# A decoder layer on one core: the attention drain in another order, row normalization on ScalarE, sums beside the shared expert, one expert number read per tile

## Chip, cores and metric

One NeuronCore of a Trainium2 chip runs the whole kernel in one launch. The metric is the device time of an execution in microseconds (us). The times of before are three runs, with a median of 1157.37 us.

## What is computed

The input x is 64 sequences of 64 rows of 128 numbers, 4096 tokens in all; ctx has the same shape. Everything is float32. Cut to what matters:

```python
x = layernorm(x + mixer(x))            # gated convolution, selective scan
# cross attention, 16 heads of 64
lat = layernorm(x) * g_l + b_l
c   = layernorm(ctx) * g_m + b_m
q   = lat @ Wq
k,v = split(concat([c, lat], 1) @ Wkv)
a   = softmax(q k^T / 8) v
x   = layernorm(x + a @ Wout)
# mixture of experts: 32 experts, width 128, the best 4 per token
s   = softmax(x @ router_w.T + router_bias)
w4, e4 = top_k(s, 4);  w4 = w4 / sum(w4)
y   = sum_j w4[j] * (silu(x @ gate_w[e4[j]].T) * (x @ up_w[e4[j]].T)) @ down_w[e4[j]].T
y  += (silu(x @ sgate_w.T) * (x @ sup_w.T)) @ sdown_w.T        # shared expert, width 512
out = layernorm(x + y)
```

## The kernel before, in words

Tokens lie on the 128 partitions, in 32 tiles of 128 tokens. Three phases follow each other. A setup phase transposes weights, splitting those that need float32 accuracy in two parts (_hi and _lo). The mixer phase makes the first residual and normalization. back_phase does the rest, and all of the change lies in it. Every engine has its own written-out program there, in a fixed order, and the engines meet by semaphores: `wait_ge` stops an engine until a count is reached, `then_inc` raises it.

**Attention.** There are AS = 16 steps of 4 sequences each, and a step has 8 units (half of the heads of one sequence). The function `steady` runs a software pipeline: at step k the rows of sequence group k + 2 are normalized (role "prep"), group k + 1 gets its keys and queries ("front"), group k is attended ("core"), and group k − 1 is finished ("tail"): residual, layer norm, x2 written to `xall`, router logits, the four best experts (`route_x` L805, `route_l` L814, and on VectorE `route_lo`, `route_add`, `route_top`, `route_hot`, L1244 to L1273). Steps −2 to 1 and 8 to 16 are written out, 2 to 7 are a loop. The row normalization of "prep" runs on POOL: rstd by a power (L1198), then four operations (row − mean) * rstd of 128x128 (`kvn`, L1201), times a gain (L1204), plus a shift (`kvtok`, L1213). POOL also makes `pnorm`, the probabilities times 1/sum (L1185), one for each unit, on which TensorE's transposes wait. Step 16 has only the tail of the last group in it; then come the products of the shared expert for tiles 0 to 7.

**Sorting tokens by expert.** It is done in two halves (g = 0, 1) of 16 tiles. TensorE counts with a product against ones (`rank_all` L826) and makes the ranks with a triangular matrix (`rank_low` L831). VectorE copies the count (L1289), scans it (L1293), makes each expert's first tile (L1297 to L1305), the number of the expert of every tile (`experts_of` L1309 to L1313) and the place of every row (L1317, L1320). For each of a token's four choices a product `hit` (L1326) and a reduction `slotf` (L1328) give the row to write, and a cast gives `rows` (L1333). POOL then sends every tile's rows four times by indirect DMA to `xs_rows` (`scatter` L548). Half 0 does this in attention steps 9 to 11, and its 64 scatters go out in steps 11 to 16, between the pnorm products; half 1 does it in the drain.

**Drain.** It is what stands between the last unit of attention and the first product of an expert. TensorE's order there is: the tail of step 16 with `turn(0)`, `hidden(0, 0)`, `hidden(0, 1)`, `route_x(17)`, `hidden(0, 2)`, `hidden(0, 3)`, `route_l(17)`, `turn(1)`, `hidden(1, 0)`, `down(0)`, `hidden(1, 1)`, `rank_all(1)`, `rank_low(1)`, `hidden(1, 2)`, `hidden(1, 3)`, the turning of the expert numbers (L1009) and `down(1)`. `turn(q)` (L921) transposes 4 tiles, `hidden(q, c)` (L932) makes gate and up of the shared expert for one of four parts of its width with six products, `down(q)` (L946) closes four tiles with 16 products. ScalarE (`sgs` L1098) and VectorE (`sx_lo` L1438, `hsT` L1445, `sh` L1452) serve them.

**Experts.** 2 x 96 tiles of 128 sorted rows are done in NS = 12 steps of TS = 16 tiles. SP loads four tiles (`xj`) at a time and stores four results (`yj`). For a tile TensorE transposes the rows (L972), multiplies by gate and up (L978), transposes the product (L983) and multiplies by down (L989), in a pipeline over four neighbouring tiles. Which expert's weights are taken is a number in a register of TensorE's queue, loaded from `eid` in SBUF. Before each step one instruction loads the numbers of the whole step, 19 of them (L960; 2 for the step ahead of the first, 17 for step 11, one after it):

```python
first, count = (0, 2) if before else (k * TS - 1, TS + 3)
_, ids = nc.values_load_multi_w_load_instructions(
    eid[0:1, bass.ds(first + 1, count)], engines=[mybir.EngineType.PE], ...)
```

`expert_steps` writes out steps −1, 0, 11 and 12 for TensorE and loops over 1 to 10.

**Tail.** POOL gathers the four result rows of every token by indirect DMA (`gather` L554), tiles 0 to 15 during the experts' second half and 16 to 31 after them. VectorE adds each with its weight (`weigh` L1458, the "sums"), 16 operations for four tiles. After the experts TensorE makes the shared expert for tiles 8 to 31, in quarters q = 2 to 7 of four tiles. The sums of tiles 12 to 15 stand at q = 4, the moments of tiles 0 to 15 at q = 5 and 6. Behind q = 7 come, on VectorE alone, the last normalization of 16 tiles (L1524) and then, pair by pair, sums, moments and normalization of tiles 16 to 31.

## Time and profile before

| what | value |
|---|---|
| runs | 1155.81, 1157.37, 1160.32 us; median 1157.37 |
| profiled execution | 1158.61 us, its span 1156.8 us |
| mean granted TensorE clock | 0.931 |
| instructions in the trace | 21420 |
| busy: TensorE, VectorE | 956.7 us, 731.1 us |
| busy: ScalarE, POOL | 627.3 us, 567.2 us |

The span goes from the first to the last instruction; the 1.8 us between it and the profiled time lie around it. Busy time is the time in which an engine works on instructions. Waits, register operations and reads into registers are not counted in it; they belong to an engine's queue, written PEldq and the like in the rows. A time in square brackets behind a row is the idle time ahead of it, with what ended it; "issue" means that the engine waited for nothing that the profile shows. The granted clock is a share of 2.4 GHz.

### The profile page before, as it was taken

The page shows a single profiled execution, that of the slowest core. Times are in us where ns is not written, and L with a number is a line of the kernel's source. Part 1 is how long each engine was busy: PE and PEld are TensorE (multiplying, and loading weights), DVE is VectorE, ACT ScalarE, POOL GpSimd, SP SyncE. Part 2 cuts the span into 40 slices and gives each one's busy share as a digit, 9 for nine tenths or more (in the row PEclk, how much of TensorE's full clock was granted, in tenths as well). Part 3 has the DMA queues.
Part 4 walks back from the last instruction along what each step waited for, and adds up shares of the span by engine and source line. Part 5 has one row for each costly group of instructions (what it writes and reads, how often), then busy time and mean ns, then how long its engine had stood idle before and what let it go on. Part 6 is the DMA issues. An engine that isn't in the chain of part 4 may idle for free.

```text
span 1156.8 us, 21420 instructions
## 1 busy us (share of the span) xinstructions
PE 956.7 (83%) x5853; PEld 779.0 (67%) x5856; DVE 731.1 (63%) x1921; ACT 627.3 (54%) x2109; POOL 567.2 (49%) x601
## 2 busy tenths in 40 slices
PE   4538988754999999999999899998688898899960
PEld 4325655433888888888887777786577787777860
DVE  2336877841667777777778777776553444475558
ACT  3425555401766766666665666665245676675220
POOL 0012223224554445445554677755667705772774
PEclk9779999975999999999999999999878999999995
DMA  4590000004000000000000000004135545662232
GB/s 151 183 380 19 9 9 1 1 2 144 9 8 5 10 10 9 9 9 9 10 11 1 27 28 15 19 18 135 63 109 160 175 133 157 170 179 75 52 83 70
DMA packets 88359, 77.08 MB, mean 67 GB/s; under 512 B 8640, under 2 KB 78944, under 8 KB 87392
## 3 DMA queue, kind: packets, MB, share of 16 engines
q1 hardware_dynamic: 80096, 59.43, 17.0%
q0 software_dynamic: 8192, 16.79, 5.2%
q8 instruction: 34, 0.56, 0.2%
q14 instruction: 37, 0.30, 0.1%
HBM read 38.44 MB, written 35.65 MB: 64 GB/s over the span
## 4 chain that ended last, share of the span: by engine, by line
PE 53%; DVE 11%; issue 6%; ACT 4%; POOL 3%; another core or an unknown queue 0%; DVEq 0%; DMA 0%; SPq 0%; ACTq 0%; POOLq 0%
PE a_O L978 8%; PE a_Q L879 7%; PE a_O L854 7%; PE a_S L846 6%; PE a_N L909 5%; PE a_T L887 4%; PE a_T L951 2%; PE a_S L972 2%; PE a_X L989 2%; PE a_N L989 2%; DVE sh L1458 2%; ACT probs L1060 2%; PE a_O L943 2%; DVE nmx L1374 1%; PE a_S L943 1%
## 5 line engine op out<-in xcount | busy, mean ns | idle before, releaser
L1060 ACT ACTIVATE probs<-a_S,nmx 128x128 f32<-128x128 f32 x512 | 181.0, 366 | 172.0 <-DVE nmx L1374 171.7
L1185 POOL TENSOR_TENSOR pnorm<-probs,rec 128x512 f32<-128x512 f32 x128 | 133.1, 1040 | 217.3 <-DVE rec L1424 216.8
L554 POOL DMA_INDIRECT got<-y_rows,rows x128 | 125.5, 981 | 93.3 <-DMA y_rows<-yj 55.0
L879 PE MATMUL a_Q<-lat_hi,m_parts 128*128 128x256 f32 x512 | 148.1, 352 | 9.7 <-DVE lat_lo L1364 6.0
L548 POOL DMA_INDIRECT xs_rows<-xall,rows x128 | 125.2, 978 | 45.0 <-issue 34.4
L854 PE MATMUL a_O<-pT,kvtok 128*128 128x512 f32 x256 | 133.0, 601 | 12.3 <-DVE pT L1406 12.2
L846 PE MATMUL a_S<-kvT,qT 128*128 128x128 f32 x1024 | 135.9, 276 | 0.1
L846 PEld LDWEIGHTS a_S<-kvT,qT 128*128 128x128 f32 x1024 | 126.4, 193 | 0.0
L1406 DVE COPY pT<-a_T 128x512 f32<-128x512 f32 x128 | 88.2, 689 | 60.5 <-PE a_T L887 59.6
L909 PE MATMUL a_N<-oT_hi,n_parts 128*128 128x256 f32 x512 | 122.7, 303 | 1.7 <-DVE oT_lo L1380 1.7
L978 PE MATMUL a_O<-wgu,xjT 128*128 x384 | 122.9, 403 | 0.3 <-ACT xjT L1106 0.3
L1374 DVE TENSOR_REDUCE nmx<-a_S 128x4 f32<-128x512 f32 x128 | 87.5, 683 | 54.5 <-PE a_S L846 54.0
L879 PEld LDWEIGHTS a_Q<-lat_hi,m_parts 128*128 128x128 f32 x512 | 90.5, 195 | 38.7 <-issue 19.9
L1060 ACT ACTIVATION_READ_ACCUMULATOR probs<-a_S,nmx 128x1 f32 x512 | 103.9, 203 | 0.0
L909 PEld LDWEIGHTS a_N<-oT_hi,n_parts 128*128 128x128 f32 x512 | 87.8, 189 | 3.3 <-DVE oT_lo L1380 3.1
L1380 DVE TENSOR_TENSOR oT_lo<-a_O,oT_hi 128x512 fp32r<-128x512 f32 x128 | 87.2, 681 | 0.5
L1066 ACT ACTIVATE qT<-a_Q 128x512 f32<-128x512 f32 x128 | 77.8, 608 | 9.2 <-PE a_Q L879 9.2
L887 PE MATMUL a_T<-ident,pnorm 128*128 128x128 f32 x512 | 77.7, 274 | 5.6 <-POOL pnorm L1185 5.4
L1075 ACT ACTIVATE oT_hi<-a_O 128x512 fp32r<-128x512 f32 x128 | 78.9, 616 | 4.7 <-PE a_O L854 4.7
L879 PE MATMUL a_Q<-lat_lo,m_parts 128*128 128x256 f32 x256 | 73.4, 287 | 0.0
L972 PE MATMUL a_S<-ident,xj 128*128 128x128 f32 x192 | 54.3, 284 | 22.2 <-issue 22.2
L909 PE MATMUL a_N<-oT_lo,n_parts 128*128 128x256 f32 x256 | 72.1, 282 | 0.0
(267 smaller groups left out, 2191.2 us busy)
## 6 DMA issues: line engine op xcount, KB each, us to landing
xs_rows<-zero_rows SPq DMA_DIRECT2D x24, 512.0 KB, 5.4
xj<-xs_rows SPq DMA_DIRECT2D x48, 256.0 KB, 3.8
y_rows<-yj SPq DMA_DIRECT2D x48, 256.0 KB, 2.6
xin<-in_x_dram SPq DMA_DIRECT2D x8, 256.0 KB, 2.8
raw<-in_ctx_dram SPq DMA_DIRECT2D x32, 64.0 KB, 2.3
raw<-xall SPq DMA_DIRECT2D x32, 64.0 KB, 2.1
wgu<-in_L_ffn_gate_w_dram SPq DMA_DIRECT2D x2, 1024.0 KB, 7.7
wgu<-in_L_ffn_up_w_dram SPq DMA_DIRECT2D x2, 1024.0 KB, 10.7
```

The costliest lines, as they stand in the source:

```text
L548: pl.indirect_dma_start(xs_rows[g][:, :], bass.IndirectOffsetOnAxis(ap=rows[:, k, i:i + 1], axis=0), xall[:, i, :], None).then_inc(s_sc[g] ...
L554: pl.indirect_dma_start(got[:, i % GT * TOPK + k, :], None, y_rows[:, :], bass.IndirectOffsetOnAxis(ap=rows[:, k, i:i + 1], axis=0)).then_ ...
L846: last = pe.matmul(psS[u % 2][:, c * P:c * P + P], qT[g][:, b, 2 * c:2 * c + 2, :].rearrange("p h q -> p (h q)"), kvT[p2][:, b * P:b * P + ...
L854: pe.matmul(psO[u % 2][:, :], kvtok[p2][:, u % AB, :], pt[u % 2][:, :], start=True, stop=True).then_inc(s_O, 1)
L879: last = pe.matmul(psQ[:, j * AT:j * AT + AT], l, r, start=(m == 0), stop=(m == 2))
L887: last = pe.transpose(psT[:, c * P:c * P + P], pn[u % 2][:, c, :], t["ident"][:, :])
L909: last = pe.matmul(psN[:, 0:AT], l, r, start=(hd + j == 0 and m == 0), stop=(hd + j == HEADS - 1 and m == 2))
L978: pe.matmul(eG[u % 2][:, 0:2 * P], xT[u % 2][:, :], dyn(wgu, e), start=True, stop=True).then_inc(s_g, 1)
L1060: act.activation(pr[u % 2][:, c, :], psS[u % 2][:, c * P:c * P + P], ACT.Exp, bias=nmx[u % 2][:, c:c + 1], accum_out=sm[u % 2][:, c:c + 1] ...
L1185: pl.tensor_tensor(pn[u % 2][:, :, :], pr[u % 2][:, :, :], rec[u % 2][:, :].rearrange("p (c o) -> p c o", o=1).broadcast_to([P, 4, P]), AL ...
L1374: dve.tensor_reduce(nmx[u % 2][:, :], psS[u % 2][:, :].rearrange("p (c m) -> p c m", m=P), AX.X, ALU.max, negate=True).then_inc(s_mx, 1)
L1406: dve.tensor_copy(pt[u % 2][:, :], psT[:, :]).then_inc(s_ptc, 1)
```

## The change

- The drain of attention is written out and `steady` ends with step 15. Routing of the last but one pair of tiles and its residual stand in it by hand, the transposed residual goes to another bank, `route_l(17)` comes ahead of `hidden(0, 3)`, `rank_all(1)` and `rank_low(1)` come ahead of `hidden(1, 1)` and `down(0)`. VectorE does count, scan, starts, places, the rows of choice 0 and the expert numbers ahead of `hidden(1, 0)`; the rows of choices 1 to 3 of half 1 move into expert step 0.
- Scatters go out choice by choice instead of tile by tile. `hit` of half 0 is made by POOL (`meet`, step 10), `hit` has two buffers, and `rows` is written for each choice by itself. In steps 11 to 15 POOL sends 12 scatters a step instead of 9.
- `kvn` is made by ScalarE as Identity with scale rstd and bias −mean * rstd; POOL makes the bias with two 128x4 operations more.
- TensorE reads 4 expert numbers at the head of a step and then one for each tile, behind the product with gate and up.
- Sums of tiles 12 to 15 come at q = 2, moments at q = 4 and 5, sums of tiles 16 to 19 at q = 6 and 7; the last sets are three tiles and one. `c_st` lies on the memory of `wd`.

```diff
-    i, k = FIRST[g] + j // TOPK, j % TOPK
+    i, k = FIRST[g] + j % GT, j // GT
...
+SETS = [(4 * g, 4) for g in range(GT // 4)] + [(GT + 2 * p, 2) for p in range(6)] + [(28, 3), (31, 1)]
...
-        return i // 4 * 16 + k * 4 + i % 4 + 1
-    return GT * TOPK + (i - GT) // 2 * 8 + k * 2 + i % 2 + 1
+    lo, n = next((lo, n) for lo, n in SETS if lo <= i < lo + n)
+    return lo * TOPK + k * n + i - lo + 1
 def back_phase(nc, t, w, ctx_in, xall, xs_rows, y_rows, out):
...
+                ids = {}
+                def known(lo, count):
+                    _, got_ids = nc.values_load_multi_w_load_instructions(
+                        eid[0:1, bass.ds(k * TS + lo + 1, count)], engines=[mybir.EngineType.PE], min_val=0, max_val=E - 1,
+                        skip_runtime_bounds_check_because="the router keeps them in 0 .. E-1")
+                    for j in range(count):
+                        ids[lo + j] = got_ids[j]
+                before, after = isinstance(k, int) and k < 0, isinstance(k, int) and k >= NS
+                if not before:
+                    known(-1, 1 if after else 4)
                 for s in range(TS):
...
+                        if s + 2 not in ids:
+                            known(s + 2, 1)
+                        e = ids[s + 2]
                         pe.wait_ge(s_x, n + 1)
                         at_least(pe, s_hj, n - 1)
                         pe.matmul(eG[u % 2][:, 0:2 * P], xT[u % 2][:, :], dyn(wgu, e), start=True, stop=True).then_inc(s_g, 1)
+                        if tile(k, s + 3)[2] and s + 1 < TS:
+                            known(s + 3, 1)
...
             steady(pe, step)
+            route_x(AS, False)
+            pe.wait_ge(s_ol, LAST)
+            project(8)
+            project(10)
+            route_l(AS)
+            project(12)
+            project(14)
+            turn(0)
+            pe.wait_ge(s_res, AS)
+            pe.wait_ge(s_ptc, LAST)
+            finish(psT)
             hidden(0, 0)
             hidden(0, 1)
             route_x(AS + 1, None)
             hidden(0, 2)
+            route_l(AS + 1)
             hidden(0, 3)
-            route_l(AS + 1)
             turn(1)
             hidden(1, 0)
-            down(0)
-            hidden(1, 1)
             rank_all(1, psN)
             rank_low(1)
+            hidden(1, 1)
+            down(0)
             hidden(1, 2)
             hidden(1, 3)
             pe.wait_ge(s_ei, 6)
...
+            pe.wait_ge(s_pl, 4)
...
                     if s == 2 and routed(k):
                         route_h(k)
+                    if s in (4, 5) and prep:
+                        act.wait_ge(s_rs, 2 * (k + 3))
+                        at_least(act, s_kvtok, k + 2)
+                        for b in range(2 * s - 8, 2 * s - 6):
+                            act.activation(kvn[:, b, :], raw[par][:, b, :], ACT.Identity, bias=nb[:, b:b + 1], scale=rstd[:, b:b + 1]).then_inc(s_kvn, 1)
...
+            copy_x2(AS)
+            route_h(AS)
+            act.wait_ge(s_Np, LAST)
+            act.activation(res[:, :], psN[:, 0:AT], ACT.Copy).then_inc(s_res, 1)
+            turn(0)
             hidden(0, 0)
             hidden(0, 1)
+            route_h(AS + 1)
             copy_x2(AS + 1)
-            route_h(AS + 1)
             hidden(0, 2)
             hidden(0, 3)
             turn(1)
...
+            def meet(k):
+                pl.wait_ge(s_pl, 2)
+                at_least(pl, s_sl, k - 1)
+                pl.tensor_tensor(hit[k % 2][:, :, :], hot[:, 0:GT, k * E:(k + 1) * E], place[:, :, :], ALU.mult).then_inc(s_hit, 1)
...
-                        some((2, 2, 2, 1, 0, 1, 1, 0)[s])
+                        some((2, 2, 2, 1, 2, 2, 1, 0)[s])
+                    if isinstance(k, int) and k == 10 and s >= 4:
+                        meet(s - 4)
...
+                    at_least(pl, s_kvn, (AB + 1) * (k + 2))
                     pl.tensor_tensor(ve[:, :], mv[:, :, 1], t["eps"][:, 0:AB], ALU.add).then_inc(s_ve, 1)
-                    pl.wait_ge(s_ve, k + 3)
+                    pl.tensor_tensor(mn[:, :], mv[:, :, 0], neg[:, :], ALU.mult).then_inc(s_ve, 1)
+                    pl.wait_ge(s_ve, 2 * (k + 3))
                     pl.tensor_tensor(rstd[:, :], ve[:, :], t["mhalf"][:, 0:AB], ALU.pow).then_inc(s_rs, 1)
-                if s in (4, 5) and prep:
-                    for b in range(2 * s - 8, 2 * s - 6):
-                        pl.tensor_scalar(kvn[:, b, :], raw[par][:, b, :], mv[:, b, 0:1], rstd[:, b:b + 1], ALU.subtract, ALU.mult).then_inc(s_kvn, 1)
+                    pl.wait_ge(s_rs, 2 * (k + 3) - 1)
+                    pl.tensor_tensor(nb[:, :], mn[:, :], rstd[:, :], ALU.mult).then_inc(s_rs, 1)
                 if s == 6 and prep:
...
+            spread(AS)
             some(TOPK * GT)
-            pl.wait_ge(s_slot, 2)
             for j in range(TOPK * GT):
+                if j % GT == 0:
+                    pl.wait_ge(s_slot, TOPK + j // GT + 1)
                 scatter(pl, 1, j, rows, xall, xs_rows, s_sc)
             for j in range(NB):
...
+                if k == 10 and s >= 5:
+                    pick(0, s - 5)
+                    slots(0, s - 5)
+                if (k, s) == (11, 0):
+                    pick(0, 3)
+                    slots(0, 3)
+                if (k, s) == (11, 2):
                     experts_of(0)
-                if (k, s) == (11, 2):
+                if (k, s) == (11, 3):
...
+                    if isinstance(k, int) and k == 0 and 1 <= s < 10:
+                        (meet, pick_b, slots_b)[(s - 1) % 3]((s - 1) // 3 + 1)
...
+            route_lo(AS)
+            route_add(AS)
+            dve.wait_ge(s_L, 2 * (AS - 1))
+            route_top(AS)
+            route_hot(AS)
+            turn(0)
+            added(AS, psT)
+            stats_f(AS)
+            dve.wait_ge(s_fst, 2 * AS)
+            aggregate_f()
             hidden(0, 0)
+            normed(AS)
+            hidden(0, 1)
             route_lo(AS + 1)
-            hidden(0, 1)
             hidden(0, 2)
             route_add(AS + 1)
             dve.wait_ge(s_L, 2 * AS)
...
             route_hot(AS + 1)
             hidden(0, 3)
             turn(1)
-            hidden(1, 0)
             count(1, psN)
-            shared(0)
             prefix(1)
             starts(1)
+            dve.wait_ge(s_rk, 4)
+            places(1, psX[:, :].rearrange("p (t e) -> p t e", e=E))
+            meet(0)
+            pick(1, 0)
+            slots(1, 0)
             experts_of(1)
+            hidden(1, 0)
             hidden(1, 1)
-            dve.wait_ge(s_rk2, 2)
-            places(1, psX[:, :].rearrange("p (t e) -> p t e", e=E))
+            shared(0)
             hidden(1, 2)
-            slot(1, 0)
-            slot(1, 1)
...
+                if q == SH0:
+                    weights_of(1)
+                    sums(12, 4)
                 if q > SH0:
                     shared(q - 1)
-                if q == 4:
-                    dve.wait_ge(s_gA[3], 16 * TOPK * 4)
-                    dve.wait_ge(s_sh, 4)
-                    for k in range(TOPK):
-                        for j in range(4):
-                            weigh(12 + j, k)
-                if q in (5, 6):
-                    dve.wait_ge(s_acc, GT * TOPK)
-                    dve.wait_ge(s_sh, 4)
-                    for j in range(8):
-                        stats(8 * (q - 5) + j)
-                if q == 6:
-                    spread(0, GT)
+                if q in (4, 5):
+                    moments(8 * (q - 4), 8)
+                if q >= 6:
+                    sums(*SETS[GT // 4 + q - 6])
...
+            norms(0, 0, GT)
+            last = SETS[GT // 4:]
+            for p, (lo, n) in enumerate(last):
+                if p >= 2:
+                    sums(lo, n)
+                moments(lo, n)
                 if p:
-                    pair_norm(p - 1)
-            pair_norm(GT // 2 - 1)
+                    norms(p, *last[p - 1])
+            norms(len(last), *last[-1])
```

## Rows read from the trace of the kernel before

**Rows 1.** The page, busy time, share of the span and instructions of TensorE.

```profile
PE 956.7 (83%) x5853; PEld 779.0 (67%) x5856; DVE 731.1 (63%) x1921; ACT 627.3 (54%) x2109; POOL 567.2 (49%) x601
```

**Rows 2.** Windows by stage, engines' busy us, then TensorE's granted clock, DMA share, GB/s.

```profile
650.00:802.00 152.00, 143.15 (x994) 119.23 (x994) 112.51 (x285) 96.67 (x387) 108.47 (x117) 1.00 0.11 35
...
802.00:849.00 47.00, 31.82 (x164) 27.01 (x164) 26.99 (x73) 10.67 (x18) 22.64 (x25) 0.82 0.25 80
...
867.00:1040.00 173.00, 153.71 (x962) 131.41 (x961) 87.29 (x352) 117.28 (x480) 103.41 (x109) 0.95 0.59 163
...
1056.00:1121.00 65.00, 59.78 (x361) 51.85 (x359) 32.32 (x84) 19.80 (x33) 46.49 (x48) 0.97 0.20 52
...
1121.00:1157.00 36.00, 0.00 (x0) 0.00 (x0) 32.63 (x138) 2.37 (x8) 18.26 (x16) 0.53 0.34 90
```

**Rows 3.** The chain that ended last, at the heads of attention steps 8, 9 and 11.

```profile
546.99 0.98 PE a_Q L879 x6
...
578.75 0.98 PE a_Q L879 x6
...
649.91 0.98 PE a_Q L879 x6
```

**Rows 4.** Timeline of the drain: start, us, engine, line, idle before and its releaser.

```profile
822.14 0.50 PE L943 MATMUL a_S<-sx_hi,sgT_hi 128*128 128x512 f32 x1 [3.62 <-DVE sx_lo L1438]
...
824.09 4.88 PE L951 MATMUL a_T<-sdT,hsT 128*128 128x128 f32 x32
...
830.62 0.69 DVE L1289 COPY cnt<-a_N 128x512 f32<-128x512 f32 x1 [5.53 <-remote]
...
841.18 6.58 PE L951 MATMUL a_T<-sdT,hsT 128*128 128x128 f32 x32 [4.05 <-DVE hsT L1445]
...
849.53 0.41 PE L972 MATMUL a_S<-ident,xj 128*128 128x128 f32 x2 [1.77 <-issue]
```

**Rows 5.** Head of an expert step, the reads of expert numbers, the last one's successor.

```profile
905.87 0.32 PE L972 MATMUL a_S<-ident,xj 128*128 128x128 f32 x1 [1.95 <-issue]
...
L960 PEldq TENSOR_LOAD <-eid x14: 380/1830/2262, 848.8 to 1055.0; - x14
...
L960 PEldq TENSOR_LOAD <-eid x1: 380/380/380, 1055.0 to 1055.0; - x1
...
L46 PEldq EVENT_SEMAPHORE  x1: 51/51/51, 1055.4 to 1055.4; - x1
```

**Rows 6.** TensorE's queue at 1041.4 to 1042.2 and its waits in 907 to 920; that window.

```profile
L46 PEldq EVENT_SEMAPHORE  x5: 51/51/51, 1041.4 to 1042.2; - x5
...
L978 PEldq FUSED_REGOPS  x1: 46/46/46, 1041.5 to 1041.5; - x1
...
L989 PEldq FUSED_REGOPS  x1: 46/46/46, 1041.9 to 1041.9; - x1
...
L46 PEldq EVENT_SEMAPHORE  x47: 51/51/51, 907.1 to 919.4; - x47
...
907.00:920.00 13.00, 13.00 (x91) 11.49 (x91) 7.39 (x30) 10.86 (x45) 9.88 (x11) 1.00 0.63 185
```

**Rows 7.** Row normalization and scatters on POOL, a ScalarE copy, the products on VectorE.

```profile
265.39 3.14 POOL L1201 TENSOR_SCALAR kvn<-raw,a_mv,a_rstd 128x128 f32<-128x128 f32 x4
...
L1106 ACT ACTIVATE xjT<-a_S 128x128 f32<-128x128 f32 x15 | 4.1, 272 | 0.0
...
L1326 DVE TENSOR_TENSOR hit<-hot,place 128x512 f32<-128x512 bf16 x4 | 3.4, 851 | 0.0
...
L548 POOL DMA_INDIRECT xs_rows<-xall,rows x46 | 46.5, 1010 | 9.8 <-issue 9.8
```

**Rows 8.** Timeline of the shared expert's stretch: the sums at q = 4, TensorE after them.

```profile
1085.57 4.30 DVE L1458 SCALAR_TENSOR_TENSOR sh<-got,wts,sh 128x128 f32<-128x128 f32 x16
...
1090.53 0.50 PE L943 MATMUL a_O<-sx_hi,suT_hi 128*128 128x512 f32 x1 [1.91 <-DVE hsT L1445]
```

**Rows 9.** A window of the mixer, columns as in rows 2.

```profile
200.00:250.00 50.00, 33.95 (x119) 21.36 (x117) 35.80 (x49) 17.63 (x17) 14.01 (x9) 0.89 0.00 0
```

More of the change, by code:

```diff
@@ L693, in steady @@
                 step(i * 2 + 3, 1)
-            for k in range(8, AS + 1):
+            for k in range(8, AS):
                 step(k, k % 2)
@@ L794, in _ @@
             step(NS - 1, None, 1)
[L796 removed]
+            for lo, n in SETS:
                 sp.wait_ge(s_ob, lo + n)
@@ L1143, in _ @@
             root(0, GT)
-            for p in range(GT // 2):
-                root(GT + 2 * p, 2)
+            for lo, n in SETS[GT // 4:]:
+                root(lo, n)
         @block.gpsimd
@@ new lines, in _, with norms @@
+            shared(NSH - 1)
+            dve.wait_ge(s_w, 6)
+            def norms(number, lo, n):
+                dve.wait_ge(s_csd, number + 1)
+                dve.reciprocal(c_rs[:, lo:lo + n], c_sd[:, lo:lo + n]).then_inc(s_crs, 1)
+                dve.wait_ge(s_crs, number + 1)
+                for i in range(lo, lo + n):
+                    norm(i)
+            norms(0, 0, GT)
[4 more added lines that the diff above has]
+                moments(lo, n)
```

228 lines of the change are left out of this document (104 added, 124 removed).

## The prediction

> **What bounds the kernel now.** The page's busy shares come first: TensorE is busy 83% of the span [rows 1]. The windows by stage say where that average is made, and show its granted clock near full but for 0.82 in the drain [rows 2]. In the attention stretch from 650 to 802 us TensorE is busy 94% of the time. In the drain of attention, 802 to 849, it is busy 31.8 of 47 us. In the ten looped expert steps it is busy 153.7 of 173 us, in the shared expert 59.8 of 65, and in the last 36 us not at all: there VectorE is busy 32.6. So a saving on another engine pays only where TensorE waits for that engine, and everything put on TensorE's own queue in the expert stage is paid in full unless TensorE has slack there.
>
> The chain that ended last gives the length of an attention step: one takes 31.76 us (546.99 to 578.75), but the two steps in which the first half of the tokens is ranked take 71.2 us together, 7.6 more than two plain ones [rows 3]. The timeline of the drain shows TensorE waiting 3.62 us for sx_lo and 4.05 us for hsT, and VectorE waiting 5.53 us for the count of the second half, which stands on TensorE's queue behind down(0) [rows 4].
>
> **The rows on reading expert numbers** decide the most. Before every expert step TensorE's queue reads 19 numbers at once; the array then stands still for 1.95 us, with "issue" as the releaser, and the 14 reads have a median of 1.83 us. The read of a single number, ahead of the last part, takes 0.38 us, and the queue's next operation starts 0.4 us after its start, in times rounded to 0.1: I price a single read at 0.44 us, its bar and half of such an operation's spacing [rows 5]. The other work of the queue is small: seven operations (five waits, two register operations) lie between 1041.4 and 1042.2, some 0.12 us each, and 47 waits stand in a 13 us window with 15 tiles, a good three per tile; the code adds two to three register operations. So a tile in the loop needs 0.68 us of the queue, a written-out one 0.59 [rows 6]. The array needs more: 13.00 of 13 us are busy there, and 16 tiles take 14.0 us, 0.876 us a tile. The array bounds a tile today with 0.2 us to spare.
>
> **The change, part by part.**
> *Row normalization.* Ahead of the first attention step four POOL operations take 3.14 us on the path. Four ScalarE activations of 128x128 at 0.27 us are 1.1, and POOL's new product adds some 0.3: −1.5 us. In the steady steps TensorE is the bound and ScalarE's 1.1 us lie beside it: 0. If ScalarE's probabilities came late for it, it would cost up to 1.1 us a step; POOL's lost 3.15 us speak against that. Bounds −3 to +4 for all steps [rows 7].
> *Ranking the first half.* The four products of 0.85 us leave VectorE for POOL in step 10. Of the 7.6 us excess I take back 2; between 0, if the count and prefix set it, and 3.4, if all of it is this [rows 3, 7].
> *Scatters.* Steps 11 to 15 issue 12 instead of 9 a step, where 46 took 46.5 us busy; 14 more are 14 us of POOL, and the normalization's 9.4 (three steps of 3.14) leave it. POOL's load in that window rises from 108.5 to about 113 of 152 us. The pnorm products that TensorE waits for stand on the same queue behind up to two scatters: taken at 0, bounds −3 to +4. The new order waits for its rows one choice at a time, which only moves waits of POOL [rows 2, 7].
> *The drain.* Routing of the second pair is placed one hidden product earlier, and the count goes ahead of down(0). VectorE then starts the count when its mask is made. The mask of the second pair is made just ahead of sx_lo, which lets TensorE go on at 822.14; one product (1.4 us) earlier, and rank_all right behind, gives the count at about 820 instead of 830.6. The chain behind it is about 7.4 us of VectorE (copy, scan, starts, places, one product, one reduce, experts), and then four hidden tiles paced at 1.4 us, which end at about 831.7. The two blocks of down take 4.9 and 6.6 us now; down(1) at 5.7, and 1.8 us to the first expert product, give 839 instead of 849.5: −10.5 us; −14 if the clock stays up and the hidden tiles are not held back, −7 if ScalarE and VectorE are late by one tile each [rows 4]. Three of the four slot computations of the second half move into expert step 0, on a VectorE that is half idle, and the scatters behind them have until step 5 to land: 0.
> *The expert steps.* A tile in the loop now has the queue's 0.68, one read at 0.44, and one register operation for its address at 0.12: 1.24 us, more than the array's 0.876. A step is 15 x 1.24 = 18.6, one tile without a read 0.9, and the read of four numbers at its head. That read lies between 0.4 (one number) and 1.95 (nineteen with its gap); I take 1.6, since little of the gap scales with the count. Together 21.1 us against 17.3: +38 for ten steps, and +1 each for the two written-out steps (15 x 1.02 + 0.9 + 0.8 = 17.0 against some 16): **+40**. Lower end: no address operation, 1.12 a tile, +21. Upper end: reads 25% dearer (the reads of nineteen range up to 2.26 from a median of 1.83), 1.35 a tile and 2 at the head, 23.1 a step, +60 [rows 2, 5, 6].
> *The tail.* The sums of four tiles (16 operations, 4.3 us) leave the last stretch for the time of the shared expert, where VectorE is idle half the time; TensorE already pays 1.91 us for a like block there. −4.3 for what leaves, −0.6 for fewer pairs' waits, +1.4 for a second block in TensorE's way: −3.5. If the gathers of the last tiles, which run beside it, set the end, nothing is gained. Bounds −4.5 to +1 [rows 2, 8].
>
> Sum: −1.5 −2 +0 −10.5 +40 −3.5 = +22.5, on a profiled execution of 1158.61 us: 1181.1. The median of the runs is 1.24 us below that execution: **1180 us**.
>
> **A rule against it.** The single read at 1055.0 occupied the queue 0.38 us by its row and 0.4 by the next start [rows 5]. The Trainium skill, "Perfetto Trace Analysis", section Sequencer-only Instruction, says that the profiler's bar covers only the execution, with the pushing of semaphores behind it unseen; this case's trace agrees, the gap behind the bar being some 0.05 us. By the bars alone a loop tile would be 1.18 us and the sum 9 us lower.
>
> **Rivals.**
> *B, the reads hide.* If TensorE's queue ran far enough ahead of the array, the reads would pass while products wait in line. Then a step costs 16 x 0.876 plus about 1 us, 15.0 against 17.3, so −23, and the whole is −1.5 −2 −10.5 −23 −3.5 = −40.5: **1117 us**, faster. It decides when a read with its address costs under 0.2 us net a tile; for it speaks that the array is fully busy between two heads. Against: the same queue serves all operations in order, its slack is 0.2 us a tile and the row shows 0.4, and a head's read, 1.83 us in the median, is seen as 1.95 us of standing array [rows 5, 6]. Chance 0.13.
> The Trainium skill, "TensorE: Matmul & The Clock Gate", opening table, gives the TensorE queue a depth of 64; by that rule the time would be rival B's. The trace bears it out only in part, as above: the waits on other engines' results in every tile keep the run-ahead short.
> *C, only the bare read is paid.* No address operation, drain and tail at their best: +21 −1.5 −2 −14 −4.5 = −1: **1156 us**, no change that can be told. Chance 0.13.
> *D, the clock follows.* An array busy 71% of the time may lose its clock: between 200 and 250 us it is busy 34 of 50 and its granted clock is 0.89 [rows 9]. A tile at 1.2 GHz takes 1.75 us, 0.51 more than 1.24; if a third of some 190 tiles is so, +32: **1212 us**. Chance 0.07.
> *The forecast*, reads paid in full at 2.4 GHz: chance 0.67.
>
> **How the numbers follow.** About 0.5%, some 6 us, can be told from no change. Slower by more: forecast and D, 0.74, less a little where the forecast's low end meets a good drain; with C partly on either side, slower 0.73, same 0.12, faster 0.15. The range must leave out no more than 0.2: it leaves out B and most of D, takes in most of C, and ends above at the forecast plus its upper expert bound (+20) and some of the drain's: 1150 to 1206.
>
> **What the profile would show.** TensorE's queue with some 195 reads instead of 14, nearly all single at about 0.38 us; the array busy about 70% in the expert loop with "issue" as the releaser of small gaps in each tile; the expert stage at about 247 us instead of 206.6. In the drain, the count near 820 and the first expert product near 839. On POOL no normalization of raw rows; steady steps of 31.8 us as before. In the last stretch VectorE busy about 4 us less. The forecast falls if a looped step takes under 18 us, which is rival B; if the bars stay at 0.38 but steps take over 22.5, the clock or a dearer head is at work; and if the drain's first expert product comes after 845, the mask of the second pair was not the late thing.

## The result, and the profile after

| | before | changed |
|---|---|---|
| median of 11 runs | 1156.98 us | 1161.66 us |
| lowest to highest | 1155.44 to 1165.02 | 1160.89 to 1164.36 |
| profiled execution, its span | 1158.61, 1156.8 us | 1164.36, 1162.6 us |

The changed kernel takes 1.0038 times the time of before, 95% interval 1.0021 to 1.0055: 0.4% longer, where the prediction had 2%. The page of the changed kernel has TensorE busier, as in [rows 1]:

```profile
PE 991.2 (85%) x5855; PEld 770.2 (66%) x5856; DVE 728.0 (63%) x1923; ACT 651.9 (56%) x2173; POOL 527.2 (45%) x574
```

The windows by stage of the changed kernel answer to [rows 2]: attention from 650, the drain, the looped expert steps, the shared expert, the last stretch.

```profile
650.00:804.00 154.00, 143.11 (x993) 118.73 (x992) 112.44 (x285) 101.53 (x400) 114.05 (x125) 1.00 0.14 43
804.00:839.00 35.00, 28.14 (x166) 22.61 (x166) 22.34 (x63) 10.61 (x18) 9.62 (x12) 0.95 0.22 73
858.00:1047.00 189.00, 185.42 (x956) 124.52 (x957) 86.35 (x351) 116.07 (x477) 103.19 (x108) 1.00 0.54 149
1064.00:1129.00 65.00, 59.96 (x362) 51.98 (x362) 36.43 (x103) 19.90 (x34) 46.58 (x48) 0.97 0.18 53
1129.00:1163.00 34.00, 0.00 (x0) 0.00 (x0) 28.73 (x122) 2.36 (x8) 17.31 (x17) 0.56 0.34 95
```

The drain has shrunk from 47 to 35 us with nearly the same work in it, the looped expert steps have grown from 173 to 189 us with the same number of products. Note the trap in the third row: TensorE is "busy" 185 of 189 us, though it does what took it 154 before. The bars of neighbouring products overlap: in the kernel before, the six products of a tile have bars of 0.27 to 0.38 us, 1.86 us in sum, in 0.876 us. Fed more slowly they still cover nearly all of the time; only the length of the stage tells.

Cut at the same instructions in both traces (the first moments of raw rows, the first transposes of `kvtok` in each step, the last oT_lo, the first transpose of an expert's rows, `turn(2)`, the last product, the end), the 5.8 us are:

| stage | before | changed | difference | predicted |
|---|---|---|---|---|
| setup and mixer, untouched | 262.61 | 265.86 | +3.25 | 0 |
| first row normalization | 8.65 | 7.52 | −1.1 | −1.5 |
| attention steps up to 9 | | | −0.2 | 0 |
| step 10 (ranking) | 36.04 | 33.76 | −2.3 | −2 |
| steps 11 to 13 | 99.46 | 100.64 | +1.2 | 0 |
| step 14 to the last oT_lo | 56.62 | 57.56 | +0.9 | 0 |
| drain, to the first expert transpose | 47.54 | 34.89 | −12.6 | −10.5 |
| experts | 206.40 | 225.73 | **+19.3** | **+40** |
| shared expert and last stretch | 100.88 | 98.15 | −2.7 | −3.5 |
| sum | 1156.8 | 1162.6 | +5.8 | +22.5 |

The rows behind the drain, in the form of [rows 4], are VectorE's copy of the count, `down(1)` and the first expert transpose of the changed kernel's timeline:

```profile
822.73 0.69 DVE L1338 COPY cnt<-a_N 128x512 f32<-128x512 f32 x1 [3.39 <-PE a_N L840]
...
833.73 3.84 PE L967 MATMUL a_T<-sdT,hsT 128*128 128x128 f32 x32 [0.32 <-DVE hsT L1506]
838.69 0.41 PE L990 MATMUL a_S<-ident,xj 128*128 128x128 f32 x2 [1.12 <-DVE sh L1513]
```

`down(1)` no longer waits 4.05 us, and it takes 3.84 us instead of 6.58, since the granted clock stays up (0.95 against 0.82 in the windows). The first expert transpose comes at 838.69, predicted for 839 although the trace starts 3.25 us late.

The steps of attention, where the chain that ended last (first and third row) and TensorE's timeline (second) show the heads of steps 9, 11 and 12, as in [rows 3]:

```profile
580.74 0.98 PE a_Q L903 x6
```

```profile
649.59 0.39 PE L903 MATMUL a_Q<-lat_hi,m_parts 128*128 128x256 f32 x1 [0.48 <-DVE lat_lo L1439]
```

```profile
683.51 0.97 PE a_Q L903 x6
```

Steps 9 and 10 take 68.85 us instead of 71.16. The row normalization of the first step on ScalarE, and the wait of POOL's gain for it, come from their timelines:

```profile
269.00 1.65 ACT L1123 ACTIVATE kvn<-raw,a_nb,a_rstd 128x128 f32<-128x128 f32 x4 [28.42 <-POOL a_nb L1254]
...
270.73 1.26 POOL L1257 TENSOR_TENSOR kvn<-kvn,gain 128x512 f32<-128x512 f32 x1 [1.76 <-ACT kvn L1123]
```

1.65 us instead of the 3.14 of [rows 7] (I had 1.1: one took 0.41 us, not the 0.27 of my nearest row).

**The expert steps.** The reads on TensorE's queue over the whole stage, where [rows 5] had 14 with a median of 1830 ns:

```profile
L976 PEldq TENSOR_LOAD <-eid x193: 294/307/658, 838.7 to 1063.3; - x193
L976 PEldq FUSED_REGOPS  x150: 42/46/46, 858.5 to 1045.6; - x150
```

And three tiles of a looped step, by the start of their first transpose:

```profile
900.30 0.27 PE L990 MATMUL a_S<-ident,xj 128*128 128x128 f32 x1
...
901.60 0.27 PE L990 MATMUL a_S<-ident,xj 128*128 128x128 f32 x1
...
902.66 0.27 PE L990 MATMUL a_S<-ident,xj 128*128 128x128 f32 x1
```

A tile takes 1.06 us if its read is at the median, 1.30 where the bar is 0.52. Between one single read and the next, in 140 such intervals of the loop, the mean is 1.147 us; a step of 16 tiles takes 19.0 us instead of 17.3. So the reads are paid on TensorE's queue as the forecast had it (150 operations for their addresses too), but not at 1.24 us a tile.

The 17.3 us of before are a mean of two kinds of steps. Two neighbouring looped steps of the kernel before, as windows:

```profile
887.80:905.80 18.00, 16.06 (x96) 13.64 (x96) 7.87 (x32) 11.77 (x48) 13.73 (x15) 0.91 0.57 169
905.80:922.30 16.50, 14.49 (x96) 12.53 (x97) 7.88 (x32) 11.70 (x48) 12.54 (x14) 1.00 0.61 179
```

Five of the ten looped steps took 18.0 to 18.6 us at a granted clock of 0.91, the other five 16.4 to 16.5 at 1.00. In the changed kernel the clock is 1.00 in all ten. So the single reads cost some 25 us in the loop, and some 8 of them came back with the clock.

### The profile page after: what moved, and what is told of

It is laid out like the page before. It is cut to its first block, busy times and chain, and to the rows that moved or that the text cites. A ratio compares the mean times of both kernels' runs of the same rounds, so it can differ in the third digit from the quotient of the medians.

```text
span 1162.6 us, 21733 instructions
## 1 busy us (share of the span) xinstructions
PE 991.2 (85%) x5855; PEld 770.2 (66%) x5856; DVE 728.0 (63%) x1923; ACT 651.9 (56%) x2173; POOL 527.2 (45%) x574
## 3 DMA queue, kind: packets, MB, share of 16 engines
HBM read 38.44 MB, written 35.65 MB: 64 GB/s over the span
## 4 chain that ended last, share of the span: by engine, by line
PE 52%; DVE 9%; POOL 7%; issue 6%; ACT 4%; DMA 0%; SPq 0%; DVEq 0%; ACTq 0%; POOLq 0%
PE a_O L998 8%; PE a_Q L903 7%; PE a_O L880 6%; PE a_S L872 6%; PE a_N L851 4%; PE a_T L911 3%; PE a_X L1011 3%; PE a_N L1011 3%; POOL xs_rows L548 2%; PE a_T L967 2%; POOL pnorm L1231 2%; PE a_S L990 2%; PE a_O L959 2%; DVE sh L1519 2%; PE a_S L959 2%
## 5 line engine op out<-in xcount | busy, mean ns | idle before, releaser
L998 PE MATMUL a_O<-wgu,xjT 128*128 x384 | 118.8, 391 | 1.3 <-ACT xjT L1143 1.2
L903 PEld LDWEIGHTS a_Q<-lat_hi,m_parts 128*128 128x128 f32 x512 | 90.6, 195 | 38.3 <-issue 19.8
L1148 ACT ACTIVATE silu<-a_O 128x128 f32<-128x128 f32 x192 | 53.3, 278 | 26.4 <-PE a_O L998 11.0
```

The source lines that it names most:

```text
L903: last = pe.matmul(psQ[:, j * AT:j * AT + AT], l, r, start=(m == 0), stop=(m == 2))
L998: pe.matmul(eG[u % 2][:, 0:2 * P], xT[u % 2][:, :], dyn(wgu, e), start=True, stop=True).then_inc(s_g, 1)
```

## The experiments

Each run is an edit of the changed kernel unless it says before. "Stage" is the expert stage, from the first transpose of an expert's rows to `turn(2)`: 206.4 us before, 225.7 as changed.

**The numbers of a step at once, all else as changed.**

```diff
-                if not before:
-                    known(-1, 1 if after else 4)
+                known(TS if before else -1, 2 if before else TS + 3 if not isinstance(k, int) or k < NS - 1 else TS + 1 if k < NS else 1)
...
-                        if s + 2 not in ids:
-                            known(s + 2, 1)
...
-                        if tile(k, s + 3)[2] and s + 1 < TS:
-                            known(s + 3, 1)
```

> The changed kernel with the numbers of a whole step read at once again (19, 17 in step 11, 2 ahead of the first), all else as changed. Theory (the single reads lie on TensorE's queue and cost the expert stage its 19.3 us, 225.7 against 206.4): stage about 206 us, total about 1142. Rival (the stage got longer through the row products moved into expert step 0, or through the clock): total within 3 us of the changed kernel's 1161.7, stage still above 220. If only step 0 suffers from the moved products, stage 206 to 209.

Measured: 1143.74 us (ratio to before 0.987, 0.984 to 0.991), stage 202.2. The single reads cost the 19 us and some more; the moved row products cost nothing that shows. The stage is 4.2 us shorter than before with the same 19 numbers a read: two of the ten looped steps ran at a clock of 0.91 here, not five, and each such step is 1.6 us longer. Without the single reads the change makes the kernel 1.3% faster.

**Tile by tile in the kernel before.** The `expert_step` of the changed kernel, alone.

> The kernel before with the numbers read tile by tile (4 at a step's head, then one behind each product with gate and up), all else as before. Theory: the expert stage goes from 206.4 to about 225.5, total about 1157 + 19 = 1176, ratio about 1.016. Rival (reads hide, the stage's growth comes from elsewhere): total within 3 us of 1157.

Measured: 1179.26 us (1.018, 1.013 to 1.023), stage 224.35, all other stages behind the setup within 0.7 us of before (the profiled execution has 3.7 us more in its setup). That is +18.0 for the stage, where the experiment above gives 23.5 from the other side. At a clock of 1.00 they agree: without the long steps the kernel before would take some 198, the run above some 199, so the reads cost about 26 us both times.

**A read issued twice in a row.**

```diff
                             known(s + 3, 1)
+                            known(s + 3, 1)
```

> The changed kernel with each single read behind a product issued twice, some 178 reads more. Theory, a read with its address operation holds the queue for about 0.47 us (0.364 from the start of a 0.306 us bar to the next start, and 0.1 for the address), and with one read a tile the queue is already the bound: +0.47 a tile, 178 x 0.47 = +84 us, total about 1245; at least 178 x 0.37 = +66 if the second needs no address operation. Rival (a read waits for something that is paid once per tile, such as the port or the array's drain): a second read costs much less, under +25 us.

Measured: 1161.64 us. Its trace has 193 reads, as many as without the edit: the second was dropped when the kernel was built, so the run tells nothing of a read's price. It is the changed kernel once more, and so shows how far two executions differ by chance. These are the first moments of raw rows on VectorE in the changed kernel and in this repetition (before had them at 262.61):

```profile
265.86 0.87 DVE L1460 BATCH_NORM_STATS2 a_st<-raw 128x6 f32<-128x128 f32 x4 [4.45 <-DMA raw<-xall]
```

```profile
262.54 0.87 DVE L1461 BATCH_NORM_STATS2 a_st<-raw 128x6 f32<-128x128 f32 x4 [4.44 <-DMA raw<-xall]
```

The 3.25 us ahead of the change's first instruction belong to the single execution, not to the change; over all profiles here that point lies between 262.3 and 266.8. All stages behind it repeat within 0.6 us.

**Each number read a second time, for the product with down.**

```diff
-                        e = ids[s - 1]
+                        _, again = nc.values_load_multi_w_load_instructions(eid[0:1, bass.ds(k * TS + s, 1)], ...)
+                        e = again[0]
```

> The changed kernel with each tile's number read a second time, into another register, ahead of the product with down, one read a tile more (192). Theory (a one-number read holds the queue for 0.37 us, its address 0.12, and the queue is the bound of every tile): a looped tile from 1.13 to about 1.6 us, stage from 225.7 to about 315, total about 1250. Rival (the queue has slack once a tile is no longer bound by the array): under +30.

Measured: 1246.36 us (1.075, 1.073 to 1.078), stage 308.0. The reads, first and second, on TensorE's queue:

```profile
L976 PEldq TENSOR_LOAD <-eid x192: 294/308/852, 838.9 to 1142.1; - x192
L976 PEldq FUSED_REGOPS  x150: 42/46/46, 865.0 to 1121.3; - x150
```

```profile
L1008 PEldq TENSOR_LOAD <-eid x192: 295/302/722, 843.0 to 1146.0; - x192
L1008 PEldq FUSED_REGOPS  x30: 42/42/42, 867.3 to 1104.9; - x30
```

192 reads, with an address operation for 30 of them, lengthen the stage by 82.3 us: 0.43 us each. That is not the price of the bare read alone. The second reads with 0.06 us behind each bar make 71 us and their address operations 3.5; the bars of the first reads grew from 0.34 to 0.39 us in the mean, 9 us more. So such a read by itself is 0.37 us, where the prediction had 0.44. The queue has no slack once a tile is bound by it.

**Two numbers per read.**

```diff
-                        if tile(k, s + 3)[2] and s + 1 < TS:
-                            known(s + 3, 1)
+                        if tile(k, s + 3)[2] and s + 1 < TS and s + 3 not in ids:
+                            known(s + 3, min(2, TS + 2 - (s + 3), TS - (s + 3) if isinstance(k, int) and k == NS - 1 else TS))
```

> The changed kernel with two numbers per read, one read for two tiles (8 in a step instead of 15). Theory (a read costs mostly per instruction, the array has 0.876 us for a tile and the queue needs about 0.6 without reads): two tiles need 2 x 0.6 + 0.5 = 1.7 us of queue against 1.75 of array, so reads nearly hide: a looped step of 15 to 16 us instead of 18.9, stage about 190, total about 1127 to 1135. Rival (cost per number, as two numbers took 0.727 where one took 0.38): 2 x 0.6 + 0.85 = 2.05 us for two tiles, step about 17.5, total about 1150.

Measured: 1155.27 us (0.998, 0.996 to 0.999), stage 218.0. Neither fits well. The starts of three neighbouring tiles of this run, and one of its reads:

```profile
900.83 0.27 PE L990 MATMUL a_S<-ident,xj 128*128 128x128 f32 x1
...
902.12 0.27 PE L990 MATMUL a_S<-ident,xj 128*128 128x128 f32 x1
...
903.00 0.27 PE L990 MATMUL a_S<-ident,xj 128*128 128x128 f32 x1
```

```profile
L976 PEldq TENSOR_LOAD <-eid x1: 537/537/537, 876.0 to 876.0; - x1
```

The tile with a read takes 1.29 us, the next 0.88, the array's own time. My expectation had let the queue use the spare time of the second tile for the first. It did not: the tile without a read still takes the array's time. My reading is that every tile's waits for ScalarE and VectorE bring the queue back to the array's pace; no run takes these waits away. By it a read costs its bar plus 0.06 plus the tile's other 0.70, less 0.876, in its own tile: 0.19 us with one number, 0.42 with two.

**Four numbers per read.** As above with `min(4, ...)`, so three reads of four and one of three behind the head.

> The changed kernel with four numbers per read, one read for four tiles. What the runs have shown: in the loop a one-number read has a bar of 0.31 us, a two-number read 0.54, the four-number read at a step's head 0.34, 19 numbers 1.84; and a tile with a read takes its bar + 0.06 + 0.70 of queue, the tiles without one 0.876, with nothing carried over from tile to tile (two per read: 1.29 + 0.88 for two tiles). New theory by that: a looped step is 14.0 + 3 x 0.22 (four numbers) + 0.42 (two at its end) + 0.22 (head) + 1.1 (loop) = 16.4 us against 19.0 as changed and 16.85 with one read a step; stage about 198, total about 1138. Rival (a bar grows by 0.23 us a number away from the head, so 1.0 us for four): step 14.0 + 3 x 0.88 + 0.42 + 0.22 + 1.1 = 18.4, total about 1158.

Measured: 1136.64 us (0.981, 0.978 to 0.985), stage 200.5. A read of four and the read of three, in this run:

```profile
L976 PEldq TENSOR_LOAD <-eid x1: 328/328/328, 863.7 to 863.7; - x1
```

```profile
L976 PEldq TENSOR_LOAD <-eid x1: 924/924/924, 867.5 to 867.5; - x1
```

The ten reads of three in the loop have bars of 0.78 to 0.92 us, most of them 0.78, so four numbers take less than half of the time of three. That gave the next two runs.

**Only fours.** As the run with four, but the last read of a looped step takes four too (its last number isn't used).

> The changed kernel with every read of TensorE's queue inside a looped step a read of four numbers (at the head, and behind the products of tiles 0, 4, 8 and 12; the last one reads one number more than is used). Rule read off the runs so far: a bar is about 0.05 + 0.26 x (number of whole fours + number of single ones left over): 1 number 0.31, 2 numbers 0.54, 3 numbers 0.87, 4 numbers 0.33, 17 numbers 1.37, 19 numbers 1.84. By it the read of three goes from 0.87 to 0.33, 0.5 us a step: stage 200.5 to about 195, total about 1131. Rival (the long bar is due to its place at a step's end, not to its count): bar stays at 0.87, total within 2 us of 1136.6.

Measured: 1131.54 us (0.976, 0.974 to 0.979), stage 195.1. The median bar is 334 ns.

**Twenty numbers at once.** As the first experiment, with 20 for 19.

> The changed kernel with one read a step again, of 20 numbers instead of 19. By the same rule 20 numbers are five fours: bar 1.35 instead of 1.84, so half a microsecond a step, stage 202.2 to about 196.5, total about 1138. Rival (time grows with the numbers read): bar 1.9, total not below 1143.

Measured: 1130.87 us (0.976, 0.974 to 0.978), not told from the run before it; stage 193.8, less than the 196.5 expected. Its reads, those of the run with 19, and how long the array stood at one head in either:

```profile
L976 PEldq TENSOR_LOAD <-eid x14: 451/1364/1491, 835.6 to 1029.1; - x14
```

```profile
L976 PEldq TENSOR_LOAD <-eid x14: 452/1837/2039, 838.7 to 1040.8; - x14
```

```profile
887.81 0.32 PE L989 MATMUL a_S<-ident,xj 128*128 128x128 f32 x1 [1.47 <-issue]
```

```profile
893.04 0.32 PE L989 MATMUL a_S<-ident,xj 128*128 128x128 f32 x1 [2.11 <-issue]
```

One number more, and half a microsecond less a step. The stage is 8.4 us shorter than with 19; some 3 of them are the two steps that ran at 0.91 there, and none does here. The medians are 12.9 us apart; the rest of that is not the reads' doing, as in the profiles the setup is 3.3 us shorter and the part behind the experts 1.5.

**Twenty at once in the kernel before.**

```diff
-                first, count = (0, 2) if before else (k * TS - 1, TS + 3)
+                first, count = (0, 2) if before else (k * TS - 1, TS + 4)
```

> The kernel before with one character changed: a looped step's read takes 20 numbers instead of 19. Theory (five fours instead of four fours and three single ones, 0.5 us shorter, and shorter stands of the array, after which its clock did not fall in the run with twenty at once): stage from 206.4 to about 194 to 200, total 1146 to 1151. Rival (the gain needs the changed drain or row products): total not below 1155.

Measured: 1149.49 us (0.991, 0.989 to 0.993), stage 193.4, 13.0 less than before. Ten bars that are 0.47 us shorter are 4.7 of it. The rest, some 8 us, goes with the granted clock, as five steps at 0.91 were 1.6 us longer each; the looped steps of the kernel before and of this run, as windows:

```profile
866.80:1040.00 173.20, 153.91 (x963) 131.61 (x962) 87.29 (x352) 117.38 (x481) 103.51 (x110) 0.95 0.59 163
```

```profile
867.00:1028.00 161.00, 146.49 (x967) 126.00 (x967) 87.59 (x353) 117.67 (x483) 100.28 (x106) 1.00 0.62 174
```

The same products keep TensorE busy 7.4 us less at a clock of 1.00 than at 0.95. The array stood 1.90 to 2.05 us at a looped head before and 1.39 to 1.53 us here.

**down(0) ahead of the count again.**

```diff
+            down(0)
             rank_all(1, psN)
             rank_low(1)
             hidden(1, 1)
-            down(0)
```

> The changed kernel with one move undone on TensorE's queue: down(0) stands ahead of rank_all(1), rank_low(1) and hidden(1, 1) again. Theory (the early count is what shortens the drain): the count on VectorE comes later by down(0)'s 3.7 us and, as hidden(1, 0) now stands behind the count's chain on VectorE, so does all behind it: first expert product +3.5 us (34.9 to about 38.4 us after the last oT_lo), total about 1165. Rival (the drain is set by the rest of the written-out order, not by the count): first expert product moves by under 1 us.

Measured: 1169.92 us (1.011, 1.007 to 1.014), where about 1165 was expected. The drain takes 40.7 us instead of 34.9. The wait that has come, and the nine products behind it as a window, first here and then in the changed kernel:

```profile
830.34 0.79 PE L959 MATMUL a_O<-sx_hi,suT_hi 128*128 128x512 f32 x1 [5.54 <-DVE hsT L1506]
```

```profile
830.30:834.40 4.10, 4.06 (x9) 2.81 (x9) 1.87 (x3) 1.68 (x3) 1.64 (x2) 0.50 0.05 16
```

```profile
830.50:832.80 2.30, 2.25 (x9) 1.61 (x9) 1.81 (x3) 1.16 (x2) 0.13 (x1) 1.00 0.00 0
```

The count comes 3.7 us later, as said, but the drain is 5.8 us longer. down(0) no longer covers VectorE's chain, so TensorE stands 5.54 us instead of 1.99, and the nine products behind the stand ran at a granted clock of 0.50 (1.2 GHz) and took 1.9 us longer. So the early count, with the clock that it keeps up, is about half of the drain's 12.6 us. The other half, with the earlier routing in it, was not taken apart.

**Row normalization on POOL.** The `kvn` loop moves back from ScalarE to POOL as a subtraction and product.

> The changed kernel with the row normalization of 128x128 made by POOL again (mean, rstd by tensor_scalar; the two small operations for the bias stay, unused). Theory: ahead of the first attention step the path from the moments to the first product grows by the 1.1 us that the change gained (7.5 to 8.7 us and 0.3 for the two small operations, so about 9); steady steps stay at 32.1; steps 11 to 13, which carry 12 scatters each beside 3.15 us more of POOL, go from 33.9, 33.4, 33.4 to over 35 if POOL bounds them, unchanged if it does not. Total +1.4 to +8 us.

Measured: 1171.17 us (1.012, 1.008 to 1.015), 9.5 over the changed kernel and above the 8 expected. The first path takes 9.09 us instead of 7.52, the looped steps are unchanged, and steps 11 to 13 take 36.17, 35.64 and 35.65 us instead of 33.91, 33.37 and 33.36. With 12 scatters a step and its own normalization POOL becomes the bound, by 2.3 us a step. The move to ScalarE is what makes room for the scatters.

**Nine scatters a step.**

```diff
-                        some((2, 2, 2, 1, 2, 2, 1, 0)[s])
+                        some((2, 2, 2, 1, 0, 1, 1, 0)[s])
```

> The changed kernel with 9 scatters in each of steps 11 to 15 again instead of 12. Theory (the 2.1 us that steps 11 to 15 have lost against before are POOL's pnorm waiting behind more scatters): steps 11 to 13 go back from 33.9, 33.4, 33.4 to 33.5, 32.9, 33.0 or less, 2 us gained by the end of attention; the 15 scatters left are done in the drain (19 us more of POOL there, from about 812 on), which delays the scatters of half 1 but nothing on the path: total about 1160. Rival (the loss comes from ScalarE's normalization or the order of scatters): steps unchanged, and the drain not shorter.

Measured: 1162.37 us (1.005, 1.003 to 1.007), no different from the changed kernel. Steps 11 to 13 are 33.71, 33.17 and 33.14, half of the loss back, and step 14 to the last oT_lo is 1.0 shorter; but the drain takes 37.3 instead of 34.9. I had said that the scatters left over would delay nothing on the path. They do, by 2.4 us, as the first expert transpose shows:

```profile
835.89 0.66 PE L990 MATMUL a_S<-ident,xj 128*128 128x128 f32 x2 [4.80 <-DMA xj<-xs_rows]
```

TensorE waits 4.80 us there for the first sorted rows, where the changed kernel waited 1.12 us for VectorE. Scatters of half 0 that are left for the drain delay the rows that the experts begin with.

**Both: normalization on POOL, nine scatters.**

> The changed kernel with the row normalization on POOL and nine scatters in each of steps 11 to 15. Theory (ScalarE's normalization costs the steady steps nothing and only POOL's load counts): steps 11 to 13 at 33.5 to 33.9, 33.0 to 33.4, 33.0 to 33.4, drain as with nine scatters (37.3). If instead ScalarE's four operations are what adds the last 0.2 us, the steps are exactly before's 33.55, 32.94, 32.97. If the order of the scatters or the small operations are it, they stay at 33.7, 33.2, 33.2 or more.

Measured: 1168.46 us (1.007, 1.005 to 1.009). Steps 11 to 13 are 33.86, 33.33 and 33.56, so it is not ScalarE that adds the last 0.2 us to them; the order of the scatters or POOL's two small operations remain, not told apart. The drain takes 38.3 us, not the 37.3 expected, with 5.74 us of waiting for the first sorted rows. The last stretch takes 37.9 us: VectorE waits 1.7 us for gathers there, and POOL is done late (next experiment).

**Sums of tiles 16 to 19 behind the shared expert again.**

> The changed kernel with the sums of tiles 16 to 19 behind the shared expert again instead of at q = 6 and 7. Theory (these sums are the tail's gain): VectorE's last stretch grows by their 4.4 us, from 33.7 to 38, the shared expert's stretch on TensorE gets shorter by at most 1 us; total +3.4 to +4.4 on 1161.7. Rival (the gathers set the end, so moving sums gains nothing): total unchanged.

Measured: 1164.71 us (1.005, 1.003 to 1.006), 3 us over the changed kernel. The last stretch takes 36.7 us instead of 33.7 (38 expected), and the shared expert 0.3 less. VectorE's own share of the stretch, from the last product to its last operation, grows by 4.5 us (34.2 against 29.8), as expected. The rest lies in how the kernel closes. POOL's queue ends with a DRAIN instruction (not the drain of attention) that starts when its last gather has landed, in the changed kernel and in the kernel before:

```profile
L588 POOLq DRAIN  x1: 9217/9217/9217, 1153.1 to 1153.1; - x1
```

```profile
L581 POOLq DRAIN  x1: 9217/9217/9217, 1145.9 to 1145.9; - x1
```

In the changed kernel it is done at 1162.3 us, 0.2 us ahead of the end of the span, though VectorE's last operation ends at 1158.65 and SP, which stores the results, is done at 1160.8. In the kernel before it is done at 1155.1, ahead of SP at 1156.6. So in the changed kernel the gathers, with this instruction behind them, do set the end: between VectorE's last operation and the end lie 3.9 us instead of 2.3. With the sums behind the shared expert again it is 2.5 us. That is why 4.5 us of VectorE show as 3.

## Why the prediction was wrong

The direction and the place were right: the drain gives, the expert stage takes, and takes more. The failing step is the size of **the expert steps**, +40 with +19.3 measured; all other terms together missed by 0.7 us (−17.5 predicted, −16.8 measured behind the setup). That 0.7 is partly luck: the drain gave 2.1 us more than forecast, and the steps from 11 on took 2.1 us that were forecast at nothing.

- *The queue's work in a tile was counted twice in part.* I took six operations for a tile of before and added one for the address of the read. These are the register operations ahead of the product with gate and up in 15 tiles of before (with the 47 waits of [rows 6]), and the waits and register operations of the changed kernel in 46 tiles:

```profile
L976 PEldq ALU_OP  x13: 32/32/32, 907.6 to 918.9; - x13
```

```profile
L46 PEldq EVENT_SEMAPHORE  x143: 51/51/51, 902.0 to 957.0; - x143
L46 PEldq ALU_OP  x12: 32/32/36, 916.8 to 955.7; - x12
...
L996 PEldq ALU_OP  x3: 32/32/32, 916.9 to 954.8; - x3
```

  The arithmetic at L976, once a tile before (13 in 15 tiles, 150 in the stage), is gone but for the three at L996 (10 in the stage); the 12 at L46 belong to waits and are 40 in the stage of either kernel. So the 150 address operations stand in the place of 140 others and add next to nothing. A tile has about 5.4 operations at 0.117 us (their starts lie 0.11 to 0.13 us apart) and the address, 0.75 us, not 0.80.
- *The read.* Its bar is 0.307 us in the median and 0.342 in the mean, where the one single read of before showed 0.380. With 0.06 behind it, 0.40 instead of 0.44. Together 1.15 us a tile, and 1.147 is measured. 14 such intervals fewer by 0.09 are 1.3 us a step.
- *The head.* From the last single read of a step to the first of the next, 2.9 us pass with two tiles in them; I had 1.6 + 0.9 + 1.24. That is 0.8 us a step. The four numbers take 0.34 us there and no more than one; I had placed it near the read of nineteen.
- The sum: 19.0 us a looped step against 21.1 makes 21 us in ten steps. The written-out steps cost 2.5 us instead of 2.

Rival C, the bare read alone paid, would have given +21 for the stage, and its price was nearly right: net of the arithmetic that went, only the reads were added. Its reason, no address operation, did not hold, since 150 of them are there. It had also taken the drain and the tail at their best, 1156 us in all, and the medians are 4.7 us apart, clear of noise, where it had no change. Rival B fell: the reads do not hide, not even where half as many are issued. The Trainium skill gives the TensorE queue a depth of 64 ("TensorE: Matmul & The Clock Gate", opening table). No run here shows that depth at work on this chain: with two numbers per read the spare time of a tile without a read, some 0.3 us (0.876 less five operations at 0.117), was not carried to the next. Rival D fell too, and the other way: the granted clock rose from 0.95 to 1.00, with many short waits in the place of one stand of 1.9 us or more. The forecast had 21.1 us at full clock against a mean of 17.3 that held the slow steps, so the 8 us of the clock are inside its +40 and do not explain the miss.

Of the rest, the drain was right in its parts (the count 18 us behind the last oT_lo forecast, 18.9 measured; `down(1)` 3.8 where I had 5.7, and 1.1 where I had 1.8 behind it, hence −12.6). From step 11 on I took the three more scatters a step as free, and 2.1 us were paid, inside the bounds. The tail came out 0.8 us too large, by misses that cancel in part. VectorE's part of the last stretch got 4.1 us shorter where I had 4.9. The block in TensorE's way, +1.4, did not show (the shared expert takes 0.3 us less). And POOL's close, 1.6 us, stood in no term, though I had named the case that the gathers set the end. By the rule of the Trainium skill ("Perfetto Trace Analysis", section Sequencer-only Instruction) a bar holds the execution alone. The trace agrees: a bar of 0.306 us held the queue for 0.364.

The medians differ by 4.7 us and the profiles by 2.5 without the setup. That remainder of 2 us is the size of the setup's own scatter between executions and was not settled.

## What to carry to other kernels

Spare time of an instruction queue was not saved up where each tile ends in a wait for another engine: price an added read in its own tile. Whether another place in the tile would have been cheaper was not tested. Before a block of reads is split, look at what a read costs by its count; here one number more per block was worth 0.9% of the kernel before. And when an operation is added to a queue, list what the queue does afterwards as a whole, since an address that is computed anew may replace arithmetic that was there.

## What the runs showed of the hardware

- A read of numbers from SBUF into registers of TensorE's queue does not take time by its count. Bars, in medians or single ones: 1 number 0.31 us, 2 numbers 0.54 (0.73 for the two ahead of the first step of before), 3 numbers 0.78 (up to 0.92), 4 numbers 0.33, 17 numbers 1.38, 19 numbers 1.84, 20 numbers 1.36. That is about 0.05 us plus 0.24 to 0.28 for each whole four and for each single number left over. The value for 20 was forecast from the others.
- Behind stands of the array of 1.90 to 2.11 us at a step's head, five of ten looped steps had a mean granted clock of 0.91 in the kernel before and two of ten in the changed kernel with 19 numbers at once; the others had 1.00, those behind its longest stands of 2.11 us too. So in this span the length of the stand alone does not tell which step is slow. Behind stands of 1.2 to 1.6 us, with 20 numbers at once, all twenty looped steps of the two kernels had 1.00. A stand of 5.54 us in the drain was followed by 0.50.
- The closing DRAIN of POOL's queue took 9.217 us in every profile here. In the changed kernel the end of the span lies 9.7 us behind the landing of the last gather.
- The first 263 us, with no instruction of the change in them, vary by up to 4.5 us between executions (3.3 between two of the same kernel).
